# Four expert slots at a time, one block of 64-row products, results scaled on ScalarE

## What was changed

Slots go in fours: TensorE does the full parts of four slots, then their 64-row parts in one block, and then transposes and down products in pairs, the down products being those of the same four (before, of the pair ahead). `w1_now` and `xeT` hold four slots in place of two, the first weights and rows are made ready four slots ahead, and each pair of PSUM banks holds the up products of two slots side by side. The results are scaled by ScalarE with an activation (`Copy` with a scale) and no longer by VectorE.

```diff
@@ -76,7 +76,7 @@
         wqk_sb = sb("wqk_sb", [P, NG, D])
         rw_sb = sb("rw_sb", [P, 2 * E])
         m1_sb = sb("m1_sb", [P, E, WUP])
-        w1_now = sb("w1_now", [P, 2, WUP])
+        w1_now = sb("w1_now", [P, U, WUP])
         w2_fourth = sb("w2_fourth", [P, EM * D])
         m2_sb = sb("m2_sb", [P, E, EM * D])
...
+        xeT = sb("xeT", [P, U, 2 * P])
         ehT = [prob2[:, 4 * n:4 * n + 4, :].rearrange("p m n -> p (m n)") for n in range(3)] + [eh_fourth[:]]
...
@@ -902,20 +902,20 @@
                 pe_.transpose(ps[:, 4 + n % 2, P:2 * P], xr[:, n, DT:D], id_sb[:]).then_inc(xe_ps, 1)
 
             def up_full(g, n):
-                j, s = VB * g + n, n % 2
+                j, s, b, c = VB * g + n, n % U, n % U // 2 * 2, n % 2 * 2 * P
                 pe_.wait_ge(w1_ready, j + 1)
                 pe_.wait_ge(xe_ready, j + 1)
-                if later(j - 1):
-                    pe_.wait_ge(eh_ready, j - 1)
+                if later(g) or n >= U:
+                    pe_.wait_ge(eh_ready, j - 2 - n % 2)
                 for m in range(EM):
-                    pe_.matmul(ps[:, 2 * s + m % 2, m // 2 * P:(m // 2 + 1) * P], w1_now[:, s, m * P:(m + 1) * P],
-                               xeT[:, s, m % 2 * P:(m % 2 + 1) * P], start=(m < 2), stop=False, skip_group_check=True)
+                    pe_.matmul(ps[:, b + m % 2, c + m // 2 * P:c + (m // 2 + 1) * P], w1_now[:, s, m * P:(m + 1) * P],
+                               xeT[:, s, m % 2 * P:(m % 2 + 1) * P], start=(m < 2 and n % 2 == 0), stop=False, skip_group_check=True)
 
             def up_rest(g, n):
-                s = n % 2
+                s, b, c = n % U, n % U // 2 * 2, n % 2 * 2 * P
                 for m in range(EM):
                     r = (1 - m % 2) * DT
-                    mm = pe_.matmul(ps[:, 2 * s + m % 2, m // 2 * P:(m // 2 + 1) * P],
+                    mm = pe_.matmul(ps[:, b + m % 2, c + m // 2 * P:c + (m // 2 + 1) * P],
                                     w1_now[r:r + DT, s, EI + m // 2 * P:EI + (m // 2 + 1) * P],
                                     xeT[r:r + DT, s, (1 - m % 2) * P:(2 - m % 2) * P], start=False, stop=True, skip_group_check=True)
                 mm.then_inc(up_ps, 1)
@@ -933,25 +933,24 @@
                                     start=(q == 0), stop=(q == EM - 1))
                 mm.then_inc(down_ps, 1)
 
-            def expert_pair(g, n):
-                up_full(g, n)
-                up_full(g, n + 1)
-                up_rest(g, n)
-                up_rest(g, n + 1)
-                shifted_by(rows_T, g, n, -2)
-                shifted_by(rows_T, g, n + 1, -2)
-                shifted_by(down, g, n, 2)
-                shifted_by(down, g, n + 1, 2)
+            def expert_four(g, n):
+                for k in range(U):
+                    up_full(g, n + k)
+                for k in range(U):
+                    up_rest(g, n + k)
+                for k in range(0, U, 2):
+                    shifted_by(rows_T, g, n + k, -U)
+                    shifted_by(rows_T, g, n + k + 1, -U)
+                    down(g, n + k)
+                    down(g, n + k + 1)
 
             def expert_group(g):
-                for n in range(0, VB, 2):
-                    expert_pair(g, n)
-
-            rows_T(0, 0)
-            rows_T(0, 1)
+                for n in range(0, VB, U):
+                    expert_four(g, n)
+
+            for n in range(U):
+                rows_T(0, n)
             slot_groups(pe_, expert_group)
-            down(SLOTS // VB - 1, VB - 2)
-            down(SLOTS // VB - 1, VB - 1)
 
 
         @block.scalar
@@ -1088,27 +1087,41 @@
             def evacuate_rows(g, n):
                 j = VB * g + n
                 act.wait_ge(xe_ps, j + 1)
-                if later(j - 1):
-                    act.wait_ge(up_ps, j - 1)
-                copy(xeT[:, n % 2, :], ps[:, 4 + n % 2, 0:2 * P]).then_inc(xe_ready, 1)
+                if later(g) or n >= U:
+                    act.wait_ge(up_ps, j - U + 1)
+                copy(xeT[:, n % U, :], ps[:, 4 + n % 2, 0:2 * P]).then_inc(xe_ready, 1)
 
             def silu(g, n):
                 j = VB * g + n
-                act.wait_ge(up_ps, j + 1)
+                act.wait_ge(up_ps, j + 2 - n % 2)
                 if later(g) or n >= U:
                     act.wait_ge(down_ps, j - U + 1)
                 act.activation(ehT[n % U].rearrange("p (b k) -> p b k", b=2),
-                               ps[:, 2 * (n % 2):2 * (n % 2) + 2, 0:2 * P], ACT.Silu).then_inc(eh_ready, 1)
-
-            def expert_pair(g, n):
-                silu(g, n)
-                shifted_by(evacuate_rows, g, n, -2)
-                silu(g, n + 1)
-                shifted_by(evacuate_rows, g, n + 1, -2)
+                               ps[:, n % U // 2 * 2:n % U // 2 * 2 + 2, n % 2 * 2 * P:(n % 2 + 1) * 2 * P], ACT.Silu).then_inc(eh_ready, 1)
+
+            def evacuate_results(g, n):
+                j = VB * g + n
+                act.wait_ge(down_ps, j + 1)
+                act.wait_ge(share_ready, j + 1)
+                if later(g) or n >= U:
+                    act.wait_ge(added[n % 2], 64 * g + 16 * (n // 2 - 1))
+                act.activation(yo[:, n % 4, :], ps[:, 6 + n % 2, 0:D], ACT.Copy, scale=share[:, n:n + 1]).then_inc(yo_ready, 1)
+
+            def expert_four(g, n):
+                for k in range(U):
+                    silu(g, n + k)
+                shifted_by(evacuate_rows, g, n, -U)
+                shifted_by(evacuate_rows, g, n + 1, -U)
+                evacuate_results(g, n)
+                evacuate_results(g, n + 1)
+                shifted_by(evacuate_rows, g, n + 2, -U)
+                shifted_by(evacuate_rows, g, n + 3, -U)
+                evacuate_results(g, n + 2)
+                evacuate_results(g, n + 3)
 
             def expert_group(g):
-                for n in range(0, VB, 2):
-                    expert_pair(g, n)
+                for n in range(0, VB, U):
+                    expert_four(g, n)
 
             act.wait_ge(zeros_ready, 3)
             act.wait_ge(filled_out, 1)
...
@@ -1511,9 +1524,9 @@
 
             def first_weights(g, n, e):
                 j = VB * g + n
-                if later(g) or n > 1:
-                    dve.wait_ge(up_ps, j - 1)
-                dve.tensor_copy(w1_now[:, n % 2, :], m1_sb[:, bass.ds(e, 1), :].rearrange("p a k -> p (a k)")
+                if later(g) or n >= U:
+                    dve.wait_ge(up_ps, j - U + 1)
+                dve.tensor_copy(w1_now[:, n % U, :], m1_sb[:, bass.ds(e, 1), :].rearrange("p a k -> p (a k)")
                                 ).then_inc(w1_ready, 1)
...
@@ -1523,46 +1536,38 @@
                 dve.tensor_copy(w2_now[n % U], m2_sb[:, bass.ds(e, 1), :].rearrange("p a k -> p (a k)")
                                 ).then_inc(w2_ready, 1)
 
-            def evacuate_results(g, n):
-                j = VB * g + n
-                dve.wait_ge(down_ps, j + 1)
-                dve.wait_ge(share_ready, j + 1)
-                if later(g) or n >= U:
-                    dve.wait_ge(added[n % 2], 64 * g + 16 * (n // 2 - 1))
-                dve.tensor_scalar(yo[:, n % 4, :], ps[:, 6 + n % 2, 0:D], share[:, n:n + 1], None,
-                                  ALU.mult).then_inc(yo_ready, 1)
-
-            def expert_pair(g, n, e):
-                weigh(g, n)
-                weigh(g, n + 1)
-                destination(g, n)
-                destination(g, n + 1)
-                total(g, n)
-                total(g, n + 1)
+            def expert_four(g, n, e):
+                four = range(n, n + U)
+                for k in four:
+                    weigh(g, k)
+                for k in four:
+                    destination(g, k)
+                for k in four:
+                    total(g, k)
                 if n == 0 and not (isinstance(g, int) and g == 0):
-                    e[:] = numbers(mybir.EngineType.DVE, expert_tab, g, 0, 2, 0, E - 1)
+                    e[:] = numbers(mybir.EngineType.DVE, expert_tab, g, 0, U, 0, E - 1)
                 second_weights(g, n, e[n])
-                inverse(g, n)
-                inverse(g, n + 1)
                 second_weights(g, n + 1, e[n + 1])
-                share_of(g, n, e[n])
-                share_of(g, n + 1, e[n + 1])
-                if not isinstance(g, int) or VB * g + n + 3 < SLOTS:
-                    e += numbers(mybir.EngineType.DVE, expert_tab, g, n + 2, 2, 0, E - 1)
-                    shifted_by(lambda g, k: first_weights(g, k, e[n + 2]), g, n, -2)
-                    shifted_by(lambda g, k: first_weights(g, k, e[n + 3]), g, n + 1, -2)
-                shifted_by(evacuate_results, g, n, 2)
-                shifted_by(evacuate_results, g, n + 1, 2)
+                for k in four:
+                    inverse(g, k)
+                second_weights(g, n + 2, e[n + 2])
+                second_weights(g, n + 3, e[n + 3])
+                for k in four:
+                    share_of(g, k, e[k])
```

(22 more changed lines are left out.)

## The computation

```
probs = softmax(flat @ router_w.T); topk_probs, topk_idx = top_k(probs, 2)
balance = 1 + 0.1 * (probs.sum(axis=0) - 1) + 0.01
balanced = topk_probs / balance[topk_idx];  balanced /= balanced.sum(-1)
h = silu(einsum('th,eih->tei', flat, w1))      # flat: 8192 x 192, w1: 8 x 512 x 192
outs = einsum('tei,ehi->teh', h, w2)           # w2: 8 x 192 x 512
combined = sum over the 2 chosen experts of balanced * outs
result = h2 + combined
```

## Baseline

| what | before |
|---|---|
| time, median of 3 runs | 1662.93 us (1662.18 to 1668.36) |
| profiled execution: its time, its span | 1662.24 us, 1660.4 us |
| TensorE matmuls busy (share of the span) | 1595.7 us (96%) |
| VectorE / ScalarE / GpSimd busy | 1313.6 / 1120.2 / 1008.2 us |
| L1100, a slot's SiLU on ScalarE, 128x512, mean | 596 ns |
| L963, a slot's row copy on ScalarE, 128x256, mean | 388 ns |
| L1532, scaling of a slot's result on VectorE, 128x192, mean | 417 ns |
| L626, GpSimd's issue of an add to `out`, mean | 1686 ns |

### Its profile

How to read it: one execution, slowest core, us unless ns; L and a number is a source line. 1 busy time by engine, 2 the same in 40 slices (tenths; PEclk the granted TensorE clock), 3 DMA queues, 4 the chain that set the end, 5 groups by cost and what they waited for, 6 DMA issues and landing times.

```text
span 1660.4 us, 51752 instructions
## 1 busy us (share of the span) xinstructions
PE 1595.7 (96%) x17594; PEld 1446.4 (87%) x17594; DVE 1313.6 (79%) x4649; ACT 1120.2 (67%) x4627; POOL 1008.2 (61%) x1441
## 2 busy tenths in 40 slices
PE   4899999999999999999999999999769999999997
PEld 3788898898988888889898888888659999999997
DVE  3689999999899989989999998998755655666564
ACT  3688888888888888888888888888512222222221
POOL 3456666666666666666666666665425666666665
PEclk9999999999999999999999999999969999999999
DMA  3031200100100110010010010000023444444443
GB/s 93 9 131 57 65 23 22 29 24 21 29 24 22 26 27 22 21 29 24 21 29 24 21 26 26 21 24 22 21 67 65 66 68 68 67 67 66 63 68 39
DMA packets 63817, 67.92 MB, mean 41 GB/s; under 512 B 9857, under 2 KB 59522, under 8 KB 63362
## 3 DMA queue, kind: packets, MB, share of 16 engines
q0 software_dynamic: 28800, 32.85, 12.5%
q1 hardware_dynamic: 34242, 32.05, 6.7%
q10 hardware_dynamic: 576, 0.41, 0.1%
HBM read 30.02 MB, written 35.27 MB: 39 GB/s over the span
## 4 chain that ended last, share of the span: by engine, by line
PE 92%; DMA 2%; ACT 2%; DVE 1%; issue 1%; POOL 1%; SPq 1%; POOLq 0%; DVEq 0%
PE ps L689 11%; PE ps L931 10%; PE ps L676 8%; PE ps L758 7%; PE ps L911 7%; PE ps L739 5%; PE ps L918 4%; PE ps L718 4%; PE ps L825 4%; PE ps L812 3%; PE ps L817 3%; PE ps L749 2%; PE ps L644 2%; PE ps L645 2%; PE ps L666 2%; PE ps L776 1%
## 5 line engine op out<-in xcount | busy, mean ns | idle before, releaser
L972 ACT ACTIVATE prob<-ps,nmax 128x128 f32<-128x128 f32 x1536 | 546.8, 403 | 15.8 <-DVE nmax L1173 15.8
L972 ACT ACTIVATION_READ_ACCUMULATOR prob<-ps,nmax 128x1 f32 x1536 | 374.4, 244 | 0.0
L689 PE MATMUL ps<-id_sb,prob 128*128 128x128 f32 x1536 | 242.9, 282 | 15.2 <-DVE prob L1184 10.9
L626 POOL DMA_INDIRECT out<-prob,dest x136 | 228.0, 1676 | 45.8 <-issue 24.3
L1173 DVE TENSOR_REDUCE nmax<-ps 128x8 f32<-128x1024 f32 (+1 forms) x256 | 232.2, 948 | 25.5 <-PE ps L676 25.1
L1100 ACT ACTIVATE prob<-ps 128x512 f32<-128x512 f32 x102 | 60.8, 596 | 277.3 <-PE ps L918 277.3
L689 PEld LDWEIGHTS ps<-id_sb,prob 128*128 128x128 f32 x1536 | 180.7, 146 | 58.9 <-issue 44.4
L514 POOL TENSOR_TENSOR sd<-mv,half_sb 128x1 f32<-128x1 f32 x64 | 36.2, 566 | 226.7 <-DVE mv L1209 226.7
L963 ACT ACTIVATE prob2T<-ps 128x512 f32<-128x512 f32 x192 | 114.9, 598 | 70.0 <-PE ps L689 70.0
L963 ACT ACTIVATE probT<-ps 128x512 f32<-128x512 f32 x192 | 117.7, 614 | 58.2 <-PE ps L689 58.2
L1184 DVE TENSOR_TENSOR prob<-prob,rsum 128x1024 f32<-128x1024 f32 x128 | 155.8, 1217 | 0.1
(11 more groups left out here) (240 smaller groups left out, 4775.3 us busy)
## 6 DMA issues: line engine op xcount, KB each, us to landing
xr<-regions SPq DMA_DIRECT2D x136, 100.5 KB, 2.5
out<-h_ring SPq DMA_DIRECT2D x64, 96.0 KB
m_sb<-in_m SPq DMA_DIRECT2D x2, 3072.0 KB, 16.4
out<-prob,dest POOLq DMA_INDIRECT x136, 3.8
regions<-xs,slot POOLq DMA_INDIRECT x128, 2.7
w_sb<-in_w SPq DMA_DIRECT2D x2, 576.0 KB
xg<-in_emb,idx_sb POOLq DMA_INDIRECT x64, 3.8
regions<-zero_rows SPq DMA_DIRECT2D x1, 804.0 KB, 6.1
```

What stands on the lines that cost most here:

```text
L626: pool.indirect_dma_start(out, bass.IndirectOffsetOnAxis(ap=dest[n][:, 0:1], axis=0), yo[:, n % 4, :], None, compute_op=ALU.add).then_inc( ...
L689: mm = pe_.transpose(dst[:, n * P:(n + 1) * P], src[:, 4 * part + n, :], id_sb[:])
L972: e = act.activation(dst[:, h, :], bank[:, n * P:(n + 1) * P], ACT.Exp, bias=nm[:, h:h + 1], accum_out=ls[:, h:h + 1])
```

## Timing with the edit

The edit saved 0.51% of the run time.

The changed kernel takes 1656.88 us (median of 6 runs, 1653.28 to 1660.12); the kernel before, over 6 runs with those beside it, 1665.7 us (1662.18 to 1668.4). The ratio is 0.9949, with a 95% interval of 0.993 to 0.9967: faster by about 8.5 us (5.5 to 11.7).

The account below looks back on a forecast made before the run. The prediction took TensorE to bound the expert slots: 1662.9 us, less 10 for 34 of 68 blocks of 64-row products removed, plus 1 given back at start and end, made about 1654 us, range 1647 to 1663.

Parts of the forecast that it names:

- TensorE bounds the stage: Expert slots, last stage: TensorE is 50.00 of 50.00 us busy, so only shortening its own sequence can count.
- The size of a switch: TensorE's 64-row blocks: excesses 0.08 + 0.16 + 0.05, about 0.3 us per block; removing 34 of 68 saves about 10 us.
- ScalarE's queue: After the last 64-row product: ScalarE's work, about 2.6 us, fits closely within TensorE's about 3.0 us before it needs them.
- The way to the other side: ScalarE's in-order queue runs 0.5 us or more late per four slots, TensorE waits: 1673 us; chance of slower 0.07.
- VectorE's relief: Expert slots: taking the results off VectorE, busy 30.69 of 50.00 us, is worth nothing.
- Start and end, 1 us given back: Four rows transposed and copied ahead at the start, four results bunched on GpSimd at the end: 1 us or so lost.
- The sum: Whole kernel: 1662.9 - 10 + 1 = about 1654 us.
- The chance of 0.55 for faster by over 0.5%: Whole kernel: faster by over 0.5% given 0.55, within 0.5% 0.38, slower 0.07.

## Afterwards

### Why the prediction was right, and where it was not

**The main cause.** The kernel became faster because TensorE, which is busy without a gap in the slot stage, goes from 128-row to 64-row products and back once per four slots in place of twice. Each such block removed gives about 0.34 us: TensorE's period of four slots fell from 12.13 to 11.79 us, 11.3 us over 33 periods, and 1.3 us of that came back as one wait. With everything else of the change kept and the two blocks put back, the period was 12.18 us and the kernel stood at 0.999 (0.9977 to 1.0004) of the time before; with four blocks it was 12.96 us and 1.0149. With the 64-row products computed with all 128 rows instead (their sums then hold extra terms), in the same order, the boundaries cost nothing, although the period was longer (13.22 us). The price is 0.34 to 0.40 us for a block, entry and exit together. The Trainium skill, TensorEngine Tiling (Array Packing), Key Properties, says that changing the tiling mode drains TensorE; these traces agree in that each change cost time, and do not show the drain itself.

**TensorE bounds the stage.** Right. It was 50.00 of 50.00 us busy in both kernels between 1400 and 1450 us. With the results moved to ScalarE and nothing else, the kernel of pairs stood at 0.9993 (0.9978 to 1.0009); what changed the time was TensorE's order, and the places where another engine made it wait.

**The size of a switch: 0.3 us for a block, from three excesses.** Right in kind and slightly small. Forecast were 0.08 us where the full products end, 0.16 where the 64-row ones end and 0.05 at the first transpose. By starts, the changed kernel gained 0.08 (twice 1.87 against 3.66), 0.21 (twice 1.10 against 1.99) and 0.05. The term mis-sized was the middle one: the spacing inside a 64-row block was taken as 0.06 us from its record lengths, and blocks of 8, 16 and 32 passes, which take 0.65, 1.09 and 1.99 us, give 0.056, so that more of a block's 1.10 us was its fixed cost. 10 us forecast for the periods, 11.3 measured.

**ScalarE's queue: the margin was called close, but was expected to hold.** Its terms (two SiLUs of 0.596 us, two row copies of 0.388, one result of 0.42) add up to 2.4 us and not to the 2.6 it gave. In the steady part the result was done 1.0 us before TensorE began the down product that needs its PSUM bank (1417.11 against 1418.15):

```profile
1416.69 0.42 ACT L1108 ACTIVATE prob<-ps,share 128x192 f32<-128x192 f32 x1 [0.16 <-PE ps L931]
...
1418.15 1.47 PE L931 MATMUL ps<-hid,prob 128*128 128x192 f32 x8
```

From 1250 us on it failed in one four alone, and not by the sum of these terms. The view of waits of the changed kernel, TensorE's from 1250 us on, ScalarE's from 1250 to 1640 us:

```profile
PE ps L931 <- ACT prob L1108: 1.3, 1, 1.3
...
ACT prob L1108 <- DMA out<-prob,dest: 12.2, 7, 3.3
```

ScalarE waited seven times for an add to `out` to land before it could write a result into its buffer; only one of those waits reached TensorE, as 1.27 us of idle time. Its timeline there:

```profile
1277.40 0.42 ACT L1108 ACTIVATE prob<-ps,share 128x192 f32<-128x192 f32 x1 [3.20 <-DMA out<-prob,dest]
...
1277.71 0.65 ACT L962 ACTIVATE xeT<-ps 128x256 f32<-128x256 f32 x2
1277.96 1.54 PE L931 MATMUL ps<-w_fourth,eh_fourth 128*128 128x192 f32 x8 [1.27 <-ACT prob L1108]
```

The way to the other side named in the prediction, ScalarE late by 0.5 us or more in every four, is thus real as a mechanism, by its waits for adds, but it cost 1.3 us in all and not 20.

**VectorE's relief was called worth nothing.** This step was wrong for the kernel of fours. For the kernel of pairs it held. In fours the relief has no worth in busy time either, but the place in the queue has. With the results on VectorE behind its four copies of weights, TensorE waited 15 times, 8.8 us, and the ratio was 1.0004 (0.9993 to 1.0015): the gain of the blocks was lost whole. These waits came only in the four of each loop body in which VectorE had also paused, 1.6 and about 1 us, ahead of its copies; behind the same four copies without the pauses TensorE did not wait. With the results moved in between the copies, so that the first stands behind two, the kernel was at 0.9966 (0.9951 to 0.9981), with 2.3 us of waits, pauses and all. The prediction checked ScalarE's queue against TensorE's need, but not what VectorE's would have been; the move to ScalarE is what lets the simple order keep the gain.

**Start and end, 1 us given back.** About right: from the first transpose to the first down product it is 10.51 us against 10.21, and the end is 0.1 us later. Together with the wait of 1.3 us, 1.7 us came back where 1 was forecast.

**The sum.** Forecast: 9 us less, at 1654 us. Measured: 8.5 us less by the ratio (5.5 to 11.7), 1656.88 us. That the sum came out so close is in part luck: the periods gave 1.3 us more than forecast and 0.7 us more came back. The absolute time is 2.9 us over the forecast because the kernel before, with which it was compared, itself ran at 1665.7 us and not at the 1662.9 us the sum started from. The chance of 0.55 for faster by over 0.5% went to an outcome that lies on that bound (0.51%, interval 0.33 to 0.70%), so that the runs do not tell it from one within 0.5%.

**What stays open.** Timelines and timed runs agree only roughly. With the two blocks put back and the rest of the change kept, the timeline is 1.5 us slower than before from the first down product to the last (405.38 against 403.90 us), and the timed runs say 1.7 us faster (3.8 faster to 0.7 slower). Against the changed kernel that timeline is 11.5 us slower, while the two ratios, 0.999 and 0.9949, lie about 7 us apart. Where the 3 to 5 us go was not traced; the start of the idle products ahead of the slots, which differs by up to 7.2 us between profiled executions, moves by more than that. So the sign and the cause of the gain are shown by timelines and timed runs alike, its size per block by the timelines. In how many executions of the changed kernel waits like the one at 1277 us occur was not measured either, since one trace of it exists.

### What to carry to other kernels

Where TensorE is busy without a gap, count how often its sequence changes between products of 128 rows and of 64, and gather the narrow ones: here each block less gave 0.34 to 0.40 us, whatever its length, and buffers for it are the price. Measure such a cost by starts in the timeline, since the busy share (50.00 of 50.00 us in both kernels) does not show it, and by varying the number of blocks. Before work is grouped more coarsely, look at each engine's queue for what stands ahead of the thing that TensorE needs next: 2 us of copies ahead of a result, on an engine that had come late by its pauses, undid a gain of 8 us, and putting the results between the copies brought most of it back.

### What was not expected of the hardware

A block of 64-row products costs about 0.2 us by itself beyond its passes (a float32 product is two passes), and about 0.1 us on each side in the 128-row products next to it (full parts of 8 passes ahead of such a block: 0.98 us behind a down product, 1.08 us behind another 64-row block, where 8 x 0.1116 is 0.89). In the stage ahead of the slots, the same in every kernel here, the last products before them (L889) began between 1224.93 and 1232.14 us in eight profiled executions, although TensorE's busy time between 100 and 1200 us was 1092.40 to 1093.12 us in all of them; a single trace's span says little about a change of this size.
